# Second stage of a two-stage kernel: centred output weights, bias by VectorE, squares on ScalarE, last rows stored by group

## Chip, cores and metric
One Trainium2 chip, one core. The metric is the device time of one launch in microseconds (us), as the median of several executions.

## What is computed
```python
x = x + layernorm(attn(layernorm(x)))     # stage 1: gated complex linear recurrence
x = x + layernorm(ffn(layernorm(x)))      # stage 2
def ffn(x):                               # x: 8192 rows of 512, all float32
    shared = (silu(x @ sw1 + sb1) * (x @ sw3 + sb3)) @ sw2 + sb2      # hidden width 1024
    for k in range(2):                                                # TOPK
        e = (token * 11 + k * 7919) % 8                               # expert by row number
        out += gelu(x @ w1[e] + b1[e]) @ w2[e] + b2[e]                # hidden width 512
    return (shared + out / 2) / 2
def layernorm(x): return (x - mean(x)) / sqrt(var(x) + 1e-5)
```
The two experts of a row depend on its number modulo 8 alone: rows of residue class q need experts q and q + 1 of a rotated list. The last layernorm removes the mean of each row of the output, so a constant that is added to a whole row has no effect on the result.

## The kernel before, in words
`phase_a` is the first stage: 16 tiles of 512 rows, written to a scratch tensor `x1`. `phase_b` is the second, and the change lies there. Each engine has its own queue, written out in program order; semaphores tie the queues together.

**Stage 2, order of the work.** `steps` runs 16 steps m = 2q + hf: 8 residue classes q (`NQ`), two halves hf of 512 rows each. A step has 16 units (`UN`): 4 of the old expert, 8 of the shared network (two products each, `sw1` and `sw3`), 4 of the new expert. For each unit k TensorE makes `hidden(k)` (12 matmuls of 128x512, 24 for a shared unit, L1246 to L1251): a float32 product is three fp32r products of a high and a low part. ScalarE applies GELU or SiLU (L1362, L1371) and copies the result as `hid_hi` (L1388), VectorE makes `hid_lo` (L1466), and TensorE adds the unit into four output banks, `output(k)` (12 matmuls, L1300 to L1302, three for each bank of 128 rows). `output(k-1)` stands behind `hidden(k)` in TensorE's queue. Around the last unit TensorE also transposes the next step's normalised rows; ScalarE and VectorE split them (`xt_high` L1342, `xt_low` L1443), and the next step's `hidden(0)` waits for `xt_low(3)`.

**Bias.** At k = 0 each output bank is started by a matmul (L1299) of `bsel` (six rows of 1 or 0.5) and `brow` (the three bias rows, high and low). `bias_rows_high` (ScalarE) and `bias_rows` (VectorE, L1477) make `brow` once for each q, from a small load; two memsets of GpSimd clear the pads.

**End of a step** (`y_stat`, `norm_y`, `y_normalise`, `y_add`). For each of the four banks: VectorE takes statistics (L1483, L1486), GpSimd computes scale and offset in four small operations (L1188 to L1194), ScalarE applies them in PSUM (L1399), VectorE adds the residual rows (L1490). This runs beside the next step's first units; bank j is asked for again by `output(0)` of that step. SP then stores 512 rows (1 MB) and loads the next. After the last step it is the end of the kernel: one store of 1 MB (L1179).

**Weights.** Each 128x512 piece is loaded into one of four ring slots `stage` (L1115), copied high by ScalarE (`pieces_high`, L1354) and split low by VectorE (`pieces_low`, L1450), which frees the slot. `w2` pieces are scaled by 0.5 on the way. In the first step 36 pieces are split, so many behind each unit (`cuts`), and TensorE waits for counts of them (L1313); pieces 0 to 3 (`w1`) are split at the end of `phase_a` (L993). In the second half of each later q but the last, 8 pieces of a new expert are split behind units 5 to 12.

Of the kernel before, what the change touches and what calls it, by code (L numbers as in the profile page):

```python
# [58 lines left out]
class Shared:  # L59
# [3 lines left out]
    def __init__(self, nc, ctx):  # L63
# [26 lines left out]
        self.bsel_raw = sb("bsel_raw", [6, P])  # L90
        self.low_rows = sb("low_rows", [6, 1])
# [13 lines left out]
        self.piece_lo_done = sem("f_piece_lo_done")  # L105
        self.x_bn_done = sem("f_x_bn_done")
# [7 lines left out]
        self.brow_loaded = sem("f_brow_loaded")  # L114
# [8 lines left out]
def ffn_bias_rows(shared):  # L123
    return shared.xn[0:6, 3]
# [11 lines left out]
def phase_a(nc, d, shared, NT=NT):  # L136
    with ExitStack() as ctx:  # L137
# [158 lines left out]
        def _(sp_):  # L296
# [44 lines left out]
            for dst, src in ((shared.bsel_raw, "bsel"), (shared.low_rows, "low_rows"), (shared.b_s1, "b_s1"),  # L341
                             (shared.b_s3, "b_s3"), (shared.b_r1, "b_r1")):
                sp_.dma_start(dst[:], d[src]).then_inc(shared.consts_loaded, 16)
# [3 lines left out]
            brow_raw = ffn_bias_rows(shared)  # L347
            for at in (0, 3):
                sp_.dma_start(brow_raw[at:at + 1, :], d["b_s2"]).then_inc(shared.consts_loaded, 16)
                sp_.dma_start(brow_raw[at + 1:at + 3, :], d["b_r2"][0:2]).then_inc(shared.brow_loaded, 16)  # L350
# [372 lines left out]
        def _(dve):  # L723
# [271 lines left out]

            dve.wait_ge(xres_loaded, 16 * NT)


def phase_b(nc, d, shared, NQ=NE):


    with ExitStack() as ctx:
# [19 lines left out]
        brow_raw = ffn_bias_rows(shared)  # L1022
        brow_hi = sb("brow_hi", [6, D], F32R)
        brow = sb("brow", [P, D], F32R)
        bsel_raw, low_rows = shared.bsel_raw, shared.low_rows
        bsel = sb("bsel", [P, P], F32R)
# [3 lines left out]
        y_bn, y_mv, y_sc = shared.y_bn, shared.y_mv, shared.y_sc  # L1030
# [7 lines left out]
        brow_loaded = shared.brow_loaded  # L1038
        pads_zeroed = sem("f_pads_zeroed")
        bsel_done = sem("f_bsel_done")  # L1040
        brow_hi_done = sem("f_brow_hi_done")
        brow_done = sem("f_brow_done")
# [16 lines left out]
        y_bn_done = sem("f_y_bn_done")  # L1059
# [3 lines left out]
        y_normed = sem("f_y_normed")  # L1063
# [22 lines left out]
        def expert_pieces(slot):  # L1086
            return ([(w1_hi[:, slot, k], w1_lo[:, slot, k], 1.0) for k in range(KC)]
                    + [(w2_hi[:, slot, k], w2_lo[:, slot, k], 0.5) for k in range(KC)])

        def shared_pieces(half):  # L1090
            at = slice(half * 512, (half + 1) * 512)
            return ([(sw1_hi[:, k, at], sw1_lo[:, k, at], 1.0) for k in range(KC)]
                    + [(sw3_hi[:, k, at], sw3_lo[:, k, at], 1.0) for k in range(KC)]
                    + [(sw2_hi[:, k], sw2_lo[:, k], 1.0) for k in range(half * KC, half * KC + KC)])

        FIRST = expert_pieces(0) + shared_pieces(0) + shared_pieces(1) + expert_pieces(1)
        NF = len(FIRST)

        def pieces_after(m, q, hf, par, k):
# [13 lines left out]
        def _(sp):  # L1113
# [12 lines left out]
            def of_shared(half, k):  # L1126
                if k < 2 * KC:
# [20 lines left out]
            def step(m, q, hf, par):  # L1148
# [14 lines left out]
                if hf == 0 and not (isinstance(q, int) and q == NQ - 1):  # L1163

                    sp.wait_ge(brow_done, q + 1)
                    after_wait(sp)
                    rows = d["b_r2"][q + 1:q + 3] if isinstance(q, int) else d["b_r2"][bass.ds(q + 1, 2)]
                    for at in (0, 3):
                        sp.dma_start(brow_raw[at + 1:at + 3, :], rows).then_inc(brow_loaded, 16)
# [8 lines left out]
            sp.wait_ge(x2_ready, G * 2 * NQ)  # L1178
            sp.dma_start(ffn_rows(d["out"], NQ - 1, 1), x1[:, 1]).then_inc(x2_stored[1], 16)  # L1179
            for k in range(2):  # L1180
                sp.wait_ge(x2_stored[k], 16 * NQ)

        @block.gpsimd
        def _(pool):
# [50 lines left out]
        def _(pe):  # L1235
# [43 lines left out]
            def output(m, q, par, k, js=range(G)):  # L1279
# [7 lines left out]
                pe.wait_ge(hid_lo_done, UN * m + k + 1)  # L1287
                for j in js:
                    at = slice(j * P, (j + 1) * P)
                    bank = psum[:, OUT0 + j, :]  # L1290
                    if k == 0:

                        wait(pe, x2_ready, G * (m - 1) + j + 1)
                        if j == 0:
                            pe.wait_ge(brow_done, q + 1)
# [3 lines left out]
                        pe.matmul(bank, bsel[:], brow[:], start=True, stop=False)  # L1299
                    pe.matmul(bank, hid_hi[:, k % 2, at], w_hi, start=False, stop=False)  # L1300
# [7 lines left out]
            def step(m, q, hf, par):  # L1308
                pe.wait_ge(xt_lo_done, G * (m + 1))
                for k in range(UN):  # L1310
                    if first(m) and k in (0, 4, 8, 12):

                        pe.wait_ge(piece_lo_done, {0: KC, 4: 20, 8: 32, 12: 40}[k])  # L1313
# [5 lines left out]
                    if first(m) and k == 1:  # L1319
                        pe.wait_ge(piece_lo_done, 2 * KC)  # L1320
                        pe.wait_ge(bsel_done, 1)
# [13 lines left out]
        def _(act):  # L1335
# [10 lines left out]
            def pieces_high(m, q, hf, par, k):  # L1346
                for n, (w_hi, _, scale) in pieces_after(m, q, hf, par, k):
                    slot = n % RING if isinstance(n, int) else (k - 5) % RING
                    turn = n // RING if isinstance(n, int) else 2 * q + (NF + k - 5) // RING
# [76 lines left out]
        def _(dve):  # L1426
# [95 lines left out]
            for j in range(G):  # L1522
                y_stat(2 * NQ - 1, j)
# [60 lines left out]
```

## Time and profile before
| | |
|---|---|
| median of 3 executions | 2823.57 us (2822.76 to 2823.81) |
| the profiled execution, its own time | 2822.48 us |
| its span, first to last instruction | 2820.7 us |
| mean granted TensorE clock | 0.991 |
| TensorE busy | 2752.7 us, 98% of the span |
| VectorE, ScalarE, GpSimd busy | 1456.3, 1302.5, 243.0 us |
| stage 2 | from 1019.8 us on, steps of 111.83 us |

A time in the rows is us from the start of the span. In a timeline row stand the start, the length, engine and line, the operation, output and inputs, and in brackets how long the engine was idle before it and what released it. Rows that follow one another with the same line are merged: a row with x4 is four instructions. Matmuls overlap: each is listed with its whole latency.

### The profile page before, as it was taken

How to read it: one execution, taken by the hardware profiler on the slowest of the kernel's cores; microseconds unless marked ns; L12 is line 12 of the kernel's file. 1: busy time of each engine (PE TensorE's matmuls, PEld its weight loads, DVE VectorE, ACT ScalarE, POOL GpSimd, SP SyncE). 2: the span in 40 equal slices, each digit the busy share in tenths (PEclk: the TensorE clock that was granted, in tenths of full speed). 3: DMA queues.
4: the chain of work that ended last, by engine and by line, in shares of the span. 5: the costliest groups of instructions: out<-in, count | busy, mean ns of one | idle time of the engine just before them, and what ended most of it. 6: DMA issues, size and time to landing. Idle time of an engine off the chain costs nothing.

```text
span 2820.7 us, 29480 instructions
## 1 busy us (share of the span) xinstructions
PE 2752.7 (98%) x11136; PEld 2056.1 (73%) x11136; DVE 1456.3 (52%) x1546; ACT 1302.5 (46%) x2017; POOL 243.0 (9%) x446
## 2 busy tenths in 40 slices
PE   6899999999999899999999999999999999999998
PEld 4466555666555458888888888888888888888887
DVE  6999999999999963332232222222322223233222
ACT  7878888888887632331331322322223223133122
POOL 0100001100001100010010100100100001001000
PEclk9999999999999899999999999999999999999999
DMA  3011111112110241100100100100010010011000
GB/s 128 15 45 67 67 45 45 45 59 74 45 45 30 84 133 38 60 31 1 53 20 19 49 12 31 45 16 31 26 35 31 1 60 30 1 56 34 1 15 16
DMA packets 57856, 115.43 MB, mean 41 GB/s; under 512 B 3947, under 2 KB 4081, under 8 KB 57493
## 3 DMA queue, kind: packets, MB, share of 16 engines
q1 hardware_dynamic: 57748, 113.96, 11.6%
q8 instruction: 72, 1.18, 0.2%
q14 instruction: 36, 0.29, 0.0%
HBM read 80.40 MB, written 33.55 MB: 40 GB/s over the span
## 4 chain that ended last, share of the span: by engine, by line
PE 63%; DVE 0%; DMA 0%; POOL 0%; ACT 0%; issue 0%; POOLq 0%; DVEq 0%; ACTq 0%
PE psum L1248 12%; PE psum L1250 12%; PE psum L1249 12%; PE psum L1302 8%; PE psum L1300 8%; PE psum L1301 8%; PE psum L1242 1%; PE psum L1299 0%; DMA stage<-in_sw 0%; DVE sw_lo L1450 0%; DVE rows L1498 0%; DVE w_lo L1450 0%; POOL y_sc L1192 0%; ACT sw_hi L1354 0%; ACT psum L1399 0%
## 5 line engine op out<-in xcount | busy, mean ns | idle before, releaser
L1466 DVE TENSOR_TENSOR hid_lo<-psum,hid_hi 128x512 fp32r<-128x512 f32 x256 | 177.0, 691 | 553.6 <-ACT hid_hi L1388 553.5
L1459 DVE SCALAR_TENSOR_TENSOR psum<-psum,b_s,xn 128x512 f32<-128x512 f32 x128 | 97.2, 759 | 689.1 <-PE psum L1250 687.7
L489 PE MATMUL psum<-wout,h 128*128 128x512 f32 x960 | 422.2, 595 | 5.5 <-DVE xt_lo L740 5.5
L1248 PE MATMUL psum<-xt_hi,sw_hi 128*128 128x512 f32 x1024 | 398.5, 389 | 0.2 <-DVE sw_lo L1450 0.2
L1250 PE MATMUL psum<-xt_hi,sw_lo 128*128 128x512 f32 x1024 | 398.3, 389 | 0.0
L1249 PE MATMUL psum<-xt_lo,sw_hi 128*128 128x512 f32 x1024 | 398.3, 389 | 0.0
L489 PEld LDWEIGHTS psum<-wout,h 128*128 128x128 f32 x960 | 181.7, 190 | 229.1 <-issue 219.7
L1388 ACT ACTIVATE hid_hi<-psum 128x512 fp32r<-128x512 f32 x256 | 153.2, 598 | 363.6 <-DVE psum L1459 359.6
L1362 ACT ACTIVATE xn<-psum,b_s 128x512 f32<-128x512 f32 x128 | 88.3, 690 | 460.3 <-PE psum L1250 460.3
L463 PE MATMUL psum<-xt_hi,w_hi 128*128 128x512 f32 x512 | 234.0, 457 | 13.1 <-DVE xt_lo L740 9.9
L1371 ACT ACTIVATE psum<-psum,b_r 128x512 f32<-128x512 f32 x128 | 84.5, 660 | 317.3 <-PE psum L1250 316.0
L1248 PEld LDWEIGHTS psum<-xt_hi,sw_hi 128*128 128x128 f32 x1024 | 192.2, 188 | 40.5 <-DVE sw_lo L1450 0.6
L1250 PEld LDWEIGHTS psum<-xt_hi,sw_lo 128*128 128x128 f32 x1024 | 192.2, 188 | 39.9
L1249 PEld LDWEIGHTS psum<-xt_lo,sw_hi 128*128 128x128 f32 x1024 | 192.2, 188 | 39.9
L1248 PE MATMUL psum<-xt_hi,w_hi 128*128 128x512 f32 x512 | 202.3, 395 | 1.8 <-PEq L137 1.5
L465 PE MATMUL psum<-xt_hi,w_lo 128*128 128x512 f32 x512 | 202.8, 396 | 0.0
L464 PE MATMUL psum<-xt_lo,w_hi 128*128 128x512 f32 x512 | 202.2, 395 | 0.0
L1300 PE MATMUL psum<-w_hi,hid_hi 128*128 128x512 f32 x512 | 201.9, 394 | 0.0
L1302 PE MATMUL psum<-w_hi,hid_lo 128*128 128x512 f32 x512 | 199.7, 390 | 0.0
L1301 PE MATMUL psum<-w_lo,hid_hi 128*128 128x512 f32 x512 | 199.4, 389 | 0.0
L1249 PE MATMUL psum<-xt_lo,w_hi 128*128 128x512 f32 x512 | 199.3, 389 | 0.0
L1250 PE MATMUL psum<-xt_hi,w_lo 128*128 128x512 f32 x512 | 199.2, 389 | 0.0
(172 smaller groups left out, 4685.7 us busy)
## 6 DMA issues: line engine op xcount, KB each, us to landing
rows<-in_x SPq DMA_DIRECT2D x32, 1024.0 KB, 5.7
stage<-in_w SPq DMA_DIRECT2D x72, 256.0 KB, 3.3
x_rows<-rows SPq DMA_DIRECT2D x16, 1024.0 KB, 4.3
rows<-x_rows SPq DMA_DIRECT2D x16, 1024.0 KB, 5.6
out_rows<-rows SPq DMA_DIRECT2D x16, 1024.0 KB, 4.2
stage<-in_sw SPq DMA_DIRECT2D x24, 256.0 KB, 3.4
h<-in_w_in SPq DMA_DIRECT2D x1, 2048.0 KB, 10.4
wout<-in_w_out SPq DMA_DIRECT2D x1, 2048.0 KB, 12.4
```

The lines of the kernel that those rows point to most:

```text
L463: pe.matmul(bank, w_hi, xt_hi[:, kc], start=(kc == 0), stop=False)
L464: pe.matmul(bank, w_hi, xt_lo[:, kc], start=False, stop=False)
L465: mm = pe.matmul(bank, w_lo, xt_hi[:, kc], start=False, stop=(kc == KC - 1))
L489: mm = pe.matmul(bank, h[:, k // KC, k % KC, j * P:(j + 1) * P], wout[:, k], start=(k == 0 and not bias_first), stop=(k == HC - 1 and bias ...
L1248: pe.matmul(bank, w_hi[:, kc, at], xt_hi[:, kc], start=(kc == 0), stop=False)
L1249: pe.matmul(bank, w_hi[:, kc, at], xt_lo[:, kc], start=False, stop=False)
L1250: mm = pe.matmul(bank, w_lo[:, kc, at], xt_hi[:, kc], start=False, stop=(kc == KC - 1))
L1300: pe.matmul(bank, hid_hi[:, k % 2, at], w_hi, start=False, stop=False)
L1301: pe.matmul(bank, hid_hi[:, k % 2, at], w_lo, start=False, stop=False)
L1302: mm = pe.matmul(bank, hid_lo[:, k % 2, at], w_hi, start=False, stop=(k == UN - 1))
L1388: act.activation(hid_hi[:, k % 2], bank, ACT.Copy).then_inc(hid_hi_done, 1)
L1466: dve.tensor_tensor(hid_lo[:, k % 2], bank, hid_hi[:, k % 2].bitcast(F32), ALU.subtract).then_inc(hid_lo_done, 1)
```

## The change
- The bias matmuls and all that made their operands are removed. `output(0)` starts the banks with its own first product.
- `centre_pieces` (VectorE) takes from each row of a `w2` or `sw2` piece its mean (and applies the 0.5) before the piece is split; for the first four `w2` pieces at the end of `phase_a`. ScalarE waits for the centred piece.
- `bias_of` (VectorE, after unit 6 of the first half of each q) adds up the three biases in a [128, 512] tile and takes off their mean. The rows come by three loads of 256 KB that repeat one row on all partitions, then one for each q.
- `y_bias` (VectorE) adds it to each output bank at the end of a step; `y_bias(0)` stands between `xt_low(1)` and `xt_low(2)`.
- `y_squares` (ScalarE) sums the squares of each bank; GpSimd makes the scale of it in two operations; `y_add` applies scale and residual in one. The statistics and ScalarE's normalising pass are gone.
- In the first step the pieces are spread differently (`cuts`), and TensorE waits for `sw2` and `w2` pieces in `output`, not in `hidden`.
- The last 512 rows are stored in four parts of 128.

```diff
+def centre_pieces(dve, shared, pieces):
+    done = pieces[0][3]
+    for i, (slot, turn, scale, _) in enumerate(pieces):
+        dve.wait_ge(shared.piece_loaded[slot], 16 * (turn + 1))
+        wait(dve, shared.piece_mean, done)
+        dve.bn_stats(shared.y_bn[:, i], shared.stage[:, slot]).then_inc(shared.piece_bn_done, 1)
+    for i in range(len(pieces)):
+        dve.wait_ge(shared.piece_bn_done, done + i + 1)
+        wait(dve, shared.piece_centred, done)
+        after_wait(dve)
+        dve.bn_aggr(shared.y_mv[:, i], shared.y_bn[:, i]).then_inc(shared.piece_mean, 1)
+    for i, (slot, turn, scale, _) in enumerate(pieces):
+        dve.wait_ge(shared.piece_mean, done + i + 1)
+        after_wait(dve)
+        dve.tensor_scalar(shared.stage[:, slot], shared.stage[:, slot], shared.y_mv[:, i, 0:1], scale,
+                          ALU.subtract, ALU.mult).then_inc(shared.piece_centred, 1)
...
+            sp_.dma_start(ffn_shared_bias(shared), d["b_s2"].to_broadcast([P, D])).then_inc(shared.bias_loaded, 16)
...
+            centre_pieces(dve, shared, [(k, 1, 0.5, 0) for k in range(KC)])
             dve.wait_ge(xres_loaded, 16 * NT)
...
-                cuts = [KC, 8, 12, 16, 20, 23, 26, 29, 32, 34, 36, 38, 40, 40, 40, 40, 40, 40]
+                cuts = [KC, 8, 12, 16, 18, 20, 23, 26, 29, 31, 33, 36, 36, 38, 40, 40, 40, 40]
...
+            for k in range(2):
+                sp.dma_start(b_ex[:, k], d["b_r2"][k:k + 1].to_broadcast([P, D])).then_inc(bias_loaded, 16)
             for n in range(2 * KC, NF):
...
+                if hf == 0 and q > 0:
+                    sp.wait_ge(y_biased, G * m)
+                    sp.dma_start(b_ex[:, (q + 1) % 2], d["b_r2"][q + 1:q + 2].to_broadcast([P, D])).then_inc(
+                        bias_loaded, 16)
...
-            sp.wait_ge(x2_ready, G * 2 * NQ)
-            sp.dma_start(ffn_rows(d["out"], NQ - 1, 1), x1[:, 1]).then_inc(x2_stored[1], 16)
+            for j in range(G):
+                sp.wait_ge(x2_ready, G * (2 * NQ - 1) + j + 1)
+                sp.dma_start(ffn_rows(d["out"], NQ - 1, 1)[:, j], x1[:, 1, j]).then_inc(x2_stored[1], 16)
...
-                    scales(y_mv[:, j:j + 1], y_sc[:, :, j:j + 1], y_small, 3 * (G * m + j), y_scaled, 4 * EPS)
-            pool.memset(bsel[:].bitcast(F32), 0.0).then_inc(pads_zeroed, 1)
-            pool.memset(brow[:].bitcast(F32), 0.0).then_inc(pads_zeroed, 1)
+                    wait(pool, x2_ready, G * (m - 1) + j + 1)
+                    after_wait(pool)
+                    pool.tensor_scalar(y_sc[:, 0, j:j + 1], y_ss[:, j:j + 1], 1.0 / D, 4 * EPS,
+                                       ALU.mult, ALU.add).then_inc(y_small, 1)
+                    pool.wait_ge(y_small, G * m + j + 1)
+                    pool.tensor_tensor(y_sc[:, 0, j:j + 1], y_sc[:, 0, j:j + 1], neg_half[:, 0:1],
+                                       ALU.pow).then_inc(y_scaled, 1)
...
                 pe.wait_ge(hid_lo_done, UN * m + k + 1)
+                if first(m) and k in (0, 4, 8, 12):
+                    pe.wait_ge(piece_lo_done, {0: 2 * KC, 4: 20, 8: 32, 12: 40}[k])
...
-                        if j == 0:
-                            pe.wait_ge(brow_done, q + 1)
-                        pe.matmul(bank, bsel[:], brow[:], start=True, stop=False)
-                    pe.matmul(bank, hid_hi[:, k % 2, at], w_hi, start=False, stop=False)
+                    pe.matmul(bank, hid_hi[:, k % 2, at], w_hi, start=(k == 0), stop=False)
...
-                        pe.wait_ge(piece_lo_done, {0: KC, 4: 20, 8: 32, 12: 40}[k])
+                        pe.wait_ge(piece_lo_done, {0: KC, 4: 16, 8: 28, 12: 36}[k])
...
-            def y_normalise(m, js):
-                for j in js:
-                    act.wait_ge(y_scaled, G * m + j + 1)
-                    bank = psum[:, OUT0 + j, :]
-                    act.activation(bank, bank, ACT.Identity, bias=y_sc[:, 1, j:j + 1],
-                                   scale=y_sc[:, 0, j:j + 1]).then_inc(y_normed, 1)
+            def y_squares(m):
+                act.wait_ge(prod_done, (HS // P) * (m + 1))
+                for j in range(G):
+                    act.wait_ge(y_biased, G * m + j + 1)
+                    wait(act, y_scaled, G * (m - 1) + j + 1)
+                    if j == G - 1:
+                        act.wait_ge(y_stats, G * m + 1)
+                    act.activation((gate, xn[:, 0], xn[:, 1], gate)[j], psum[:, OUT0 + j, :], ACT.Square,
+                                   accum_out=y_ss[:, j:j + 1]).then_inc(y_stats, 1)
...
             def step(m, q, hf, par):
                 if not first(m):
-                    y_normalise(m - 1, (0,))
+                    y_squares(m - 1)
                 for k in range(UN):
                     activate(m, q, k)
                     hidden_high(m, k)
-                    if k == 0 and not first(m):
-                        y_normalise(m - 1, (1, 2, 3))
                     pieces_high(m, q, hf, par, k)
...
+            def bias_of(q):
+                b, b_next = b_ex[:, q % 2], b_ex[:, 1 - q % 2]
+                dve.wait_ge(bias_loaded, 16 * (3 + q))
+                dve.scalar_tensor_tensor(b, b, 0.5, b_sh, ALU.mult, ALU.add).then_inc(bias_small, 1)
...
+            def y_bias(m, q, j):
                 bank = psum[:, OUT0 + j, :]
+                dve.wait_ge(bias_done, q + 1)
                 dve.wait_ge(out_done, G * m + j + 1)
+                dve.tensor_tensor(bank, bank, b_ex[:, q % 2], ALU.add).then_inc(y_biased, 1)
 
             def y_add(m, hf, j):
-                dve.wait_ge(y_normed, G * m + j + 1)
-                dve.tensor_tensor(x1[:, hf, j], psum[:, OUT0 + j, :], x1[:, hf, j], ALU.add).then_inc(x2_ready, 1)
+                dve.wait_ge(y_scaled, G * m + j + 1)
+                dve.scalar_tensor_tensor(x1[:, hf, j], psum[:, OUT0 + j, :], y_sc[:, 0, j:j + 1], x1[:, hf, j],
+                                         ALU.mult, ALU.add).then_inc(x2_ready, 1)
...
                 if not first(m):
-                    for j in range(G):
-                        y_stat(m - 1, j)
-                    y_add(m - 1, prev, 0)
+                    for j in range(G - 1):
+                        y_add(m - 1, prev, j)
                 for k in range(UN):
                     product(m, k)
                     hidden_low(m, k)
                     if k == 0 and not first(m):
-                        for j in range(1, G):
-                            y_add(m - 1, prev, j)
+                        y_add(m - 1, prev, G - 1)
                     pieces_low(m, q, hf, par, k)
-                    if k == 4 and hf == 1 and not is_last(m):
-                        bias_rows(q + 1)
+                    if k == 6 and hf == 0:
+                        bias_of(q)
...
                 if not is_last(m):
-                    xt_low(m + 1, range(G))
+                    xt_low(m + 1, (0, 1))
+                    y_bias(m, q, 0)
+                    xt_low(m + 1, (2, 3))
+                else:
+                    y_bias(m, q, 0)
+                for j in range(1, G):
+                    y_bias(m, q, j)
```

## Rows read from the trace of the kernel before

**Rows 1.** Windows, one step: length, busy us by engine, PEclk, DMA share, GB/s.
```profile
core 0: us, PE busy (x) PEld busy (x) DVE busy (x) ACT busy (x) POOL busy (x), PEclk, DMA share, GB/s
...
1359.00:1471.00 112.00, 111.98 (x503) 92.51 (x502) 33.60 (x58) 32.52 (x51) 8.82 (x24) 1.00 0.12 38
```

**Rows 2.** Waits of TensorE, the two for stage 2's data: total us, times, longest.
```profile
PE psum L1299 <- DVE hid_lo L1466: 2.5, 1, 2.5
...
PE psum L1248 <- DVE sw_lo L1450: 0.2, 1, 0.2
```

**Rows 3.** Timeline of TensorE, output(0) of a late step, first and seventeenth start.
```profile
2706.17 0.39 PE L1299 MATMUL psum<-brow,bsel 128*128 128x512 f32 x1
...
2709.80 0.39 PE L1248 MATMUL psum<-xt_hi,w_hi 128*128 128x512 f32 x1
```

**Rows 4.** Timeline of TensorE, border of two steps: bank 0 ends, last, first matmul.
```profile
2697.23 0.40 PE L1302 MATMUL psum<-w_hi,hid_lo 128*128 128x512 f32 x1
...
2700.20 0.40 PE L1302 MATMUL psum<-w_hi,hid_lo 128*128 128x512 f32 x1
2700.62 0.51 PE L1248 MATMUL psum<-xt_hi,w_hi 128*128 128x512 f32 x1
```

**Rows 5.** Timeline of VectorE, same border: xt_low(2), xt_low(3), hid_lo(0).
```profile
2698.74 0.69 DVE L1443 TENSOR_TENSOR xt_lo<-psum,xt_hi 128x512 fp32r<-128x512 f32 x1 [1.20 <-ACT xt_hi L1342]
2699.87 0.69 DVE L1443 TENSOR_TENSOR xt_lo<-psum,xt_hi 128x512 fp32r<-128x512 f32 x1 [0.45 <-ACT xt_hi L1342]
...
2705.04 0.69 DVE L1466 TENSOR_TENSOR hid_lo<-psum,hid_hi 128x512 fp32r<-128x512 f32 x1 [0.41 <-ACT hid_hi L1388]
```

**Rows 6.** Timeline of ScalarE, same border: GELU of unit 0.
```profile
2703.71 0.66 ACT L1371 ACTIVATE psum<-psum,b_r 128x512 f32<-128x512 f32 x1
```

**Rows 7.** Timeline of ScalarE in stage 1: Exp's table load, then Square.
```profile
960.80 1.28 ACT L638 ACT_TABLE_LOAD   x1
...
965.05 0.60 ACT L665 ACTIVATE tanh_x<-psum 128x512 f32<-128x512 f32 x1
```

**Rows 8.** Timeline, all engines, between the stages and opening of stage 2.
```profile
1006.72 2.48 DVE L993 TENSOR_TENSOR w_lo<-stage,w_hi 128x512 fp32r<-128x512 f32 x4
...
1018.29 0.60 ACT L665 ACTIVATE tanh_x<-psum 128x512 f32<-128x512 f32 x1 [1.03 <-PE psum L535]
...
1021.28 0.74 DVE L1477 SCALAR_TENSOR_TENSOR brow<-brow_hi,low_rows,xn 6x512 fp32r<-6x512 f32 x1 [12.09 <-ACT brow_hi L1393]
...
1024.36 2.71 DVE L1498 SCALAR_TENSOR_TENSOR rows<-psum,y_sc,rows 128x512 f32<-128x512 f32 x4
...
1028.02 0.47 PE L1299 MATMUL psum<-brow,bsel 128*128 128x512 f32 x1 [2.52 <-DVE hid_lo L1466]
```

**Rows 9.** Timeline of VectorE in stage 1: eight `w_out` pieces centred.
```profile
37.46 4.82 DVE L807 BATCH_NORM_STATS2 cross<-wout 128x6 f32<-128x512 f32 x8
...
42.76 3.21 DVE L813 TENSOR_SCALAR wout<-wout,cross 128x512 f32<-128x512 f32 x8
```

**Rows 10.** Timeline, first step: hid_lo(12) on VectorE, output(12) on TensorE.
```profile
1114.00 0.69 DVE L1466 TENSOR_TENSOR hid_lo<-psum,hid_hi 128x512 fp32r<-128x512 f32 x1 [5.98 <-ACT hid_hi L1388]
...
1116.58 0.39 PE L1300 MATMUL psum<-w_hi,hid_hi 128*128 128x512 f32 x1
```

**Rows 11.** Timeline, the end: last matmul, GpSimd on bank 3, last store.
```profile
2810.21 0.39 PE L1302 MATMUL psum<-w_hi,hid_lo 128*128 128x512 f32 x1
...
2813.32 0.19 POOL L1188 TENSOR_SCALAR y_sc<-y_mv 128x1 f32<-128x1 f32 x1
...
2813.74 0.54 POOL L1192 TENSOR_TENSOR y_sc<-y_sc,neg_half 128x1 f32<-128x1 f32 x1
...
2816.09 0.38 SPq L1179 DMA_DIRECT2D out_rows<-rows  x1
```

**Rows 12.** DMA issues: KB each, median us from issue to landing.
```profile
stage<-in_w SPq DMA_DIRECT2D x72, 256.0 KB, 3.3
...
rows<-x_rows SPq DMA_DIRECT2D x16, 1024.0 KB, 5.6
out_rows<-rows SPq DMA_DIRECT2D x16, 1024.0 KB, 4.2
```

More of the change, by code:

```diff
@@ L340, in _ @@
                     shared.piece_loaded[k], 16)
[L341 to L342 removed]
+            for dst, src in ((shared.b_s1, "b_s1"), (shared.b_s3, "b_s3"), (shared.b_r1, "b_r1")):
                 sp_.dma_start(dst[:], d[src]).then_inc(shared.consts_loaded, 16)
@@ L1086, in expert_pieces @@
         def expert_pieces(slot):
-            return ([(w1_hi[:, slot, k], w1_lo[:, slot, k], 1.0) for k in range(KC)]
+            return ([(w1_hi[:, slot, k], w1_lo[:, slot, k], None) for k in range(KC)]
                     + [(w2_hi[:, slot, k], w2_lo[:, slot, k], 0.5) for k in range(KC)])
@@ L1097, in phase_b, with centred_to @@
         NF = len(FIRST)
+        scales = [p[2] for p in FIRST] + [None] * KC + [0.5] * KC
+        def centred_to(n):
+            ext = n - NF + 1
+            count = sum(x is not None for x in scales[:min(n + 1, NF)])
+            return count + (ext // 8 * KC + max(0, ext % 8 - KC) if ext > 0 else 0)
         def pieces_after(m, q, hf, par, k):
             if first(m):
-                cuts = [KC, 8, 12, 16, 20, 23, 26, 29, 32, 34, 36, 38, 40, 40, 40, 40, 40, 40]
+                cuts = [KC, 8, 12, 16, 18, 20, 23, 26, 29, 31, 33, 36, 36, 38, 40, 40, 40, 40]
                 return [(n, FIRST[n]) for n in range(cuts[k + 1], cuts[k + 2])]
@@ L1347, in pieces_high @@
                 for n, (w_hi, _, scale) in pieces_after(m, q, hf, par, k):
-                    slot = n % RING if isinstance(n, int) else (k - 5) % RING
-                    turn = n // RING if isinstance(n, int) else 2 * q + (NF + k - 5) // RING
-                    act.wait_ge(piece_loaded[slot], 16 * (turn + 1))
+                    slot, turn = n % RING, n // RING
+                    if scale is None:
+                        act.wait_ge(piece_loaded[slot], 16 * (turn + 1))
+                    else:
+                        act.wait_ge(piece_centred, centred_to(n))
                     if not first(m):
                         act.wait_ge(out_unit_done, (UN - 1) * m + KC)
-                    act.activation(w_hi, stage[:, slot], ACT.Copy, scale=scale).then_inc(piece_hi_done, 1)
+                    act.activation(w_hi, stage[:, slot], ACT.Copy).then_inc(piece_hi_done, 1)
             def activate(m, q, k):
@@ L1422, in _ @@
             steps(act, step)
-            y_normalise(2 * NQ - 1, range(G))
+            y_squares(2 * NQ - 1)
         @block.vector
@@ L1446, in pieces_low @@
             def pieces_low(m, q, hf, par, k):
-                for n, (w_hi, w_lo, scale) in pieces_after(m, q, hf, par, k):
-                    slot = n % RING if isinstance(n, int) else (k - 5) % RING
+                pieces = pieces_after(m, q, hf, par, k)
+                centred = [(n % RING, n // RING, scale, centred_to(n) - 1)
+                           for n, (_, _, scale) in pieces if scale is not None and n >= 2 * KC]
+                if centred:
+                    centre_pieces(dve, shared, centred)
+                for n, (w_hi, w_lo, _) in pieces:
                     dve.wait_ge(piece_hi_done, n + 1)
-                    dve.scalar_tensor_tensor(w_lo, stage[:, slot], scale, w_hi.bitcast(F32), ALU.mult,
-                                             ALU.subtract).then_inc(piece_lo_done, 1)
+                    dve.tensor_tensor(w_lo, stage[:, n % RING], w_hi.bitcast(F32),
+                                      ALU.subtract).then_inc(piece_lo_done, 1)
             def product(m, k):
@@ L1518, in step @@
                 if not is_last(m):
-                    xt_low(m + 1, range(G))
+                    xt_low(m + 1, (0, 1))
+                    y_bias(m, q, 0)
+                    xt_low(m + 1, (2, 3))
+                else:
+                    y_bias(m, q, 0)
+                for j in range(1, G):
+                    y_bias(m, q, j)
             steps(dve, step)
-            for j in range(G):
-                y_stat(2 * NQ - 1, j)
             for j in range(G):
```

93 lines of the change are left out of this document (32 added, 61 removed).

## The prediction

> **What bounds the kernel now.** I read the table of stretches first [rows 1]: one step of the second stage (there are 16, one for each group of 512 rows) keeps TensorE busy for 111.98 of 112.00 us at the full clock, level 1.00, which is 2.4 GHz. Then the list of TensorE's waits inside that stage [rows 2]: apart from its opening it waits 2.5 us for the first `hid_lo` and 0.2 us for a weight piece. So in the steady steps the order of matmuls is the time, and VectorE, ScalarE and GpSimd work in its shadow. What the change takes off TensorE counts in full; what it adds elsewhere counts only where TensorE would have to wait. That leaves three places to look at: the border between steps, the first step (where weights are split and loaded), and the end after the last matmul.
>
> **Bias matmuls removed.** Each step has 4 bias matmuls (L1299), one for each output bank, 64 in all. From the bias matmul of bank 0 to the first matmul behind output(0) sixteen matmuls start in 3.63 us [rows 3], 0.227 us from start to start (the listed 0.39 us is pipelined). 64 x 0.227 = **14.5 us**, 0.91 per step, all of it on the path as long as nothing else arrives late. By the Trainium skill, "TensorE: Matmul & The Clock Gate", on back-to-back matmuls, a warm 512-column matmul starts every 512/2.4 + 2.5 = 215.8 ns; by an estimate from that page the term would be 13.8 us, and the row, 11 ns longer, is what I use.
>
> **Border between steps.** TensorE's last start of a step is at 2700.20 and the next step's first at 2700.62 [rows 4], 0.42 where 0.23 would be nominal: it already waits about 0.19 us for xt_lo(3), which VectorE ends at 2700.5 [rows 5]. Anything that delays that costs directly, 15 times. The change puts y_bias(0) ahead of xt_low(2). Its release is the end of bank 0's last matmul, 2697.23 + 0.40 = 2697.63 [rows 4]; a tensor-tensor of this size on a PSUM bank takes 0.69 [rows 5], so it ends near 2698.4, and xt_low(2) starts at 2698.74 because of ScalarE. Slack 0.35, cost nothing; were that cover gone, xt_low(3) has another 0.44 of idle before it.
> Then the chain that frees the banks. y_bias(1..3) follow xt_low(3) at about 0.62 each and end near 2702.4. ScalarE is free when xt_lo(3) starts, 2699.87 [rows 5], does squares 0 and 1 behind y_bias, and ends square 3 at 2702.5 + 0.6 + 0.2 for the accumulator, near 2703.2. The GELU of unit 0 needs its 12 matmuls, so it could start at about 2703.5, and starts at 2703.71 today [rows 6]: the four squares fit ahead of it, with 0.3 us left. hid_lo(0) runs today at 2705.04 to 2705.73 [rows 5]; three y_adds of about 0.7 now stand ahead of it in VectorE's queue, the third waits for GpSimd's scale near 2703.8 and ends near 2704.5, so it is in time. output(0) begins at 2706.17 [rows 3]. y_add(3) ends near 2706.3, and bank 3 is asked for at 2706.17 + 9 x 0.227 = 2708.2. No wait, so 14.5 stands. The lower bound for the border is a gain of 0.19 x 15 = 2.9 (the bubble gone), the upper a loss of 0.3 x 15 = 4.5 (every slack I count short by 0.3).
> Square on ScalarE could need another function table than GELU. The nearest rows say no: after the load for Exp at 960.80 the Square of L665 runs at 965.05 with no load between [rows 7], and Copy already runs beside both GELU and SiLU without one. So I take nothing.
>
> **Opening of the first step.** Today VectorE makes the bias row from 1021.28, then four w2 splits until 1024.36, four residual adds until 1027.07, then hid_lo(0), and TensorE goes on at 1028.02 [rows 8]. The bias row takes 0.7 of that, and ScalarE starts its w2 copies behind two small copies and GpSimd's two memsets, which go too (0.9, an estimate: the block begins at about 1019.7 and the first copy needs 0.6). The same queue starts some 1.6 us sooner. **1.6 us**. The next wait, for piece 20 ahead of hidden(4), 0.2 to 0.35 us [rows 2], goes too: the change asks there for piece 16 only, and for 20 after hidden(5), 13 us later. **0.3 us**.
> Centring costs VectorE, for the eight `w_out` pieces of the first stage, 37.46 to 45.97 [rows 9]: statistics 0.60 and subtraction 0.40 for each and little between, 1.06 per piece; for two pieces with their waits 2.1. The four w2 pieces are centred at the end of the first stage, where VectorE ends at 1009.2 and ScalarE's last squares, 1018.29 and on, hold the border [rows 8]: the loads are issued by 1009.6 and land 3.3 us later, + 4.3 is 1017.2, covered; if that cover were gone it would cost up to 4.3. Pieces 16 to 19 (after units 2 and 3) are now due behind hidden(5), covered. The three 256 KB bias loads on SP's queue stand ahead of the wait for the first ring slot, the later ones behind the x loads; none blocks a piece. bias_of, five operations and about 3 us of VectorE, comes after unit 6 in a gap of 6 us; product(7) may slip by 0.6 in the first step, with over 3 us of slack behind it.
> Pieces 38 and 39 are the **new wait**. They are centred after hid_lo(12), which ends at 1114.6 [rows 10]; + 2.1 centring = 1116.7, then the second ScalarE copy with its handover 0.7 and the second split 0.7, so 1118.2 to 1118.4, while output(12) would begin at 1116.58 [rows 10] and now asks for piece 40. TensorE waits **1.8 us**, once; queued behind on VectorE is hid_lo(13), which is not due before output(13). Bounds 0.8 (centring overlaps the copies) and 3. In the eight-piece refills of later steps one piece is centred for each unit (1.3 us in a gap of 6), and nobody asks for them before the next pair of steps. Cost nothing.
>
> **The end.** Today the last matmul ends at 2810.21 + 0.39 = 2810.6 and the store goes out at 2816.09 [rows 11]: GpSimd takes four operations in turn for each bank, then ScalarE and VectorE one each. After: y_bias(3) 0.7, square 0.6 + 0.2, GpSimd's two operations 0.19 + 0.54 with gaps of 0.2, y_add 0.73, hand-overs of 0.1 each: 3.3 to 3.7 us, store near 2814.2. Gain 1.9. The last store is 256 KB instead of 1 MB. Stores of 1 MB land in 4.2 us, loads of 1 MB in 5.6 and of 256 KB in 3.3 [rows 12]; bounds for the small store are 4.2 - 2.3 = 1.9 and 3.3, and I take 2.4, nearer the row that is a store: 1.8 more. **3.7 us**, bounds 2.5 and 4.7.
>
> **Sum.** 14.5 + 1.6 + 0.3 - 1.8 + 3.7 = 18.3 us. The profiled execution took 2822.48 us (span 2820.7 and 1.8 around it) and would take 2804.2; it lies 1.1 under the median 2823.57, so as a median I say **2805.2**.
>
> **Rivals.** (a) *The border slips.* y_bias(0) or the squares come late and part of the 0.91 per step turns into a wait for xt_lo or hid_lo. For it: xt_lo(3) is already last there [rows 4]. Against: the slacks above. At 0.3 us a border, 2809.7. (b) *The first step's weights come late.* Slots are held longer by centring and the loads bunch with the two 1 MB transfers; 4 us more wait before units 8 or 12, 2809.2. Against: deadlines were moved back by the change itself. (c) *Slower: the table is swapped at each border.* If Square is not in GELU's set, each of the 15 borders gets two loads of 1.28 [rows 7], and the end one. The first hides mostly in ScalarE's idle time after 2699.87; the second, ahead of the GELU, is exposed for about 1.0, since ScalarE has 0.3 left. That gives 15 + 1.3 back and 2821.5; with both exposed, 38.5 + 1.3 and 2845. The kernel is slower from 1.15 us exposed a border on; I put it at 2833. Against: Square after Exp without a load. The Trainium skill, "ScalarE: Activation LUTs", on what a table load costs, gives about 2.66 us with its drain; an estimate from that is nearer the upper end, while this trace has the next activation 1.29 us behind the load. (d) *The change doesn't shorten the step*, because TensorE's spacing is set by something I don't see: 2822. Against: no idle time in [rows 1].
>
> **How the numbers follow.** Forecast 0.72, (a) 0.12, (b) 0.08, (c) 0.04, (d) 0.04. A difference under 0.2% (5.6 us) could not be told from none here. Faster: forecast, (a) and (b), which lie 14 us under the median: 0.92. Within: (d), 0.04. Slower: (c), 0.04. The range: downwards the border bubble and the end's better bound, 2805.2 - 2.9 - 1.0, 2801; upwards (a) and (b) with the worse bounds of the end and the wait, 2811.
>
> **What the profile after would show.** Right: no L1299; steps of 110.9 us; ScalarE's four squares with no table load between them and the GELU; one TensorE wait for a weight split near unit 12 of the first step, of 1 to 3 us; the first wait for `hid_lo` under 1.2 us; from last matmul to last store under 3.9 us. Wrong: steps longer than 111.1 with a wait for xt_lo, or 30 more table loads; a wait at the border between the stages because of centring; or several waits for pieces in the first step.

## The result, and the profile after

The kernel after takes **2807.03 us** (median of 4 runs, 2806.56 to 2807.84) against 2823.69 before (4 runs, 2822.76 to 2824.45): 16.7 us less, ratio 0.9942, 95% interval 0.993 to 0.9955. The prediction was 2805.2 in a range of 2801 to 2811, 1.8 us less than measured. The profiled execution took 2806.85 us, its span is 2805.1 (before 2822.48 and 2820.7).

The page of the kernel after, total busy time of the engines and DMA issues:

```profile
PE 2742.3 (98%) x11072; PEld 2046.3 (73%) x11072; DVE 1522.5 (54%) x1646; ACT 1297.0 (46%) x2072; POOL 222.3 (8%) x316
...
stage<-in_w SPq DMA_DIRECT2D x72, 256.0 KB, 3.4
out_rows<-rows SPq DMA_DIRECT2D x15, 1024.0 KB, 4.2
```

The 64 matmuls are gone from PE, VectorE has 66 us more and GpSimd 21 us less to do, and neither number says anything about the time: that is read where TensorE starts and waits. First a steady step, as in [rows 1], one group of 512 rows (length, busy us by engine, PEclk, DMA share, GB/s):

```profile
core 0: us, PE busy (x) PEld busy (x) DVE busy (x) ACT busy (x) POOL busy (x), PEclk, DMA share, GB/s
1358.50:1469.40 110.90, 110.88 (x497) 91.59 (x497) 37.81 (x65) 32.18 (x54) 7.49 (x17) 1.00 0.11 39
```

TensorE is still never idle. From the second step's first matmul (1136.59) to the last step's (2689.66) 14 steps pass, 110.93 us each; before they took 111.84 (1134.93 to 2700.62). That is 0.90 per step. From the second step's start to the last matmul it is 1661.76 us instead of 1675.28: 13.5 us in the 15 steps behind the first.

The border, TensorE: the last matmul of a step, the first two of the next, and output(0)'s first, as in [rows 4] and [rows 3]:

```profile
2689.24 0.40 PE L1327 MATMUL psum<-w_hi,hid_lo 128*128 128x512 f32 x1
2689.66 0.50 PE L1273 MATMUL psum<-xt_hi,w_hi 128*128 128x512 f32 x1
2689.99 0.40 PE L1274 MATMUL psum<-xt_lo,w_hi 128*128 128x512 f32 x1
...
2695.22 0.39 PE L1325 MATMUL psum<-w_hi,hid_hi 128*128 128x512 f32 x1
```

VectorE at the same border, as [rows 5]: y_bias(0), xt_low(2) and (3), three y_adds, hid_lo(0):

```profile
2686.77 0.70 DVE L1509 TENSOR_TENSOR psum<-psum,b_ex 128x512 f32<-128x512 f32 x1 [0.21 <-PE psum L1327]
2687.77 0.69 DVE L1459 TENSOR_TENSOR xt_lo<-psum,xt_hi 128x512 fp32r<-128x512 f32 x1 [0.30 <-ACT xt_hi L1364]
2688.91 0.69 DVE L1459 TENSOR_TENSOR xt_lo<-psum,xt_hi 128x512 fp32r<-128x512 f32 x1 [0.45 <-ACT xt_hi L1364]
...
2691.31 2.21 DVE L1513 SCALAR_TENSOR_TENSOR rows<-psum,y_sc,rows 128x512 f32<-128x512 f32 x3
...
2694.08 0.69 DVE L1486 TENSOR_TENSOR hid_lo<-psum,hid_hi 128x512 fp32r<-128x512 f32 x1 [0.56 <-ACT hid_hi L1412]
```

And ScalarE there: the last of the four squares with its accumulator, then the GELU of [rows 6]:

```profile
2691.44 0.60 ACT L1422 ACTIVATE xn<-psum 128x512 f32<-128x512 f32 x1
2691.93 0.19 ACT L1422 ACTIVATION_READ_ACCUMULATOR xn<-psum 128x1 f32 x1
2692.76 0.66 ACT L1395 ACTIVATE psum<-psum,b_r 128x512 f32<-128x512 f32 x1 [0.63 <-PE psum L1275]
```

y_bias(0) ends at 2687.47 and xt_low(2) starts 0.30 later, for ScalarE's sake: the new operation lies in a gap. xt_low(3) ends at 2689.60 and TensorE goes on at 2689.66, 0.42 from start to start, as before. There is no table load between the squares and the GELU (stage 2 has 33 loads before and after, where GELU and SiLU change within a step), and the GELU, 3.10 us into the step, waited for TensorE, not for the squares (before it came at 3.09).

What did change is in the first step. TensorE, at its opening and around unit 12:

```profile
1020.75 0.47 PE L1273 MATMUL psum<-xt_hi,w_hi 128*128 128x512 f32 x1 [1.54 <-PEq L158]
...
1027.16 0.50 PE L1325 MATMUL psum<-w_hi,hid_hi 128*128 128x512 f32 x1 [0.73 <-DVE hid_lo L1486]
...
1114.13 0.39 PE L1275 MATMUL psum<-xt_hi,w_lo 128*128 128x512 f32 x1
1116.53 0.64 PE L1325 MATMUL psum<-w_hi,hid_hi 128*128 128x512 f32 x1 [2.01 <-DVE w_lo L1470]
1116.97 0.63 PE L1326 MATMUL psum<-w_lo,hid_hi 128*128 128x512 f32 x1
...
1119.53 0.63 PE L1326 MATMUL psum<-w_lo,hid_hi 128*128 128x512 f32 x1
...
1120.25 0.40 PE L1325 MATMUL psum<-w_hi,hid_hi 128*128 128x512 f32 x1
```

VectorE ahead of that wait: hid_lo(12), the two pieces centred (statistics, subtraction), their split:

```profile
1111.79 0.69 DVE L1486 TENSOR_TENSOR hid_lo<-psum,hid_hi 128x512 fp32r<-128x512 f32 x1 [2.08 <-ACT hid_hi L1412]
1112.39 1.27 DVE L135 BATCH_NORM_STATS2 y_bn<-stage 128x6 f32<-128x512 f32 x2
...
1113.90 0.88 DVE L144 TENSOR_SCALAR stage<-stage,y_mv 128x512 f32<-128x512 f32 x2
...
1115.09 1.29 DVE L1470 TENSOR_TENSOR w_lo<-stage,w_hi 128x512 fp32r<-128x512 f32 x2 [0.30 <-ACT w_hi L1378]
```

And the windows of the same stretch (columns as above; the granted clock is the third from the right):

```profile
1112.00:1114.00 2.00, 2.00 (x11) 1.65 (x10) 1.95 (x6) 0.00 (x0) 0.00 (x0) 1.00 0.00 0
...
1116.00:1118.00 2.00, 1.47 (x4) 1.22 (x5) 1.07 (x2) 0.72 (x2) 0.00 (x0) 0.67 0.00 0
1118.00:1120.00 2.00, 2.00 (x7) 1.54 (x6) 0.00 (x0) 0.00 (x0) 0.00 (x0) 0.50 0.00 0
...
1122.00:1124.00 2.00, 2.00 (x11) 1.65 (x10) 0.00 (x0) 0.06 (x1) 0.00 (x0) 1.00 0.00 0
```

The predicted wait is there, once, 2.01 us (2.17 over the usual spacing: 1114.13 to 1116.53 less 0.227). Behind it comes something the prediction did not have: the granted clock is at level 0.50, 1.2 GHz, and the matmuls start 0.43 us apart (1116.53 to 1119.53, seven spacings in 3.00) instead of 0.227. PE counts as fully busy there, 2.00 of 2.00; only the count (x7 instead of x11), the lengths of 0.63 and the clock column tell.

The end, to be held against [rows 11]: last matmul, the y_adds, GpSimd's last operation, the four stores:

```profile
2798.35 0.39 PE L1327 MATMUL psum<-w_hi,hid_lo 128*128 128x512 f32 x1
...
2799.45 3.10 DVE L1513 SCALAR_TENSOR_TENSOR rows<-psum,y_sc,rows 128x512 f32<-128x512 f32 x4
...
2800.22 2.69 SPq L1201 DMA_DIRECT2D out_rows<-rows  x4
...
2801.23 0.54 POOL L1240 TENSOR_TENSOR y_sc<-y_sc,neg_half 128x1 f32<-128x1 f32 x1
```

From the last matmul's start to the end of the span it is 6.75 us, before 10.49: 3.74 gained, in two parts. The last store is issued some 4.2 us behind that start instead of 5.9, and it needs about 2.5 us to the end instead of 4.6.

**The sum in the trace.** Later steps +13.52; first step 115.84 instead of 115.14, so -0.70; the end +3.74; and stage 2 starts at 1020.75 instead of 1019.79, -0.96. Together 15.6, the difference of the spans. The last term is not put down to the change, as that start scatters by as much from execution to execution: it lay at 1020.69 in another profile of the kernel before and at 1019.95 in another of the kernel after, and between 1019.49 and 1021.37 in the experiments.

### The profile page after: what moved, and what is told of

Same layout as the page of the kernel before. It is cut to its first block, busy times and chain, and to the rows that moved or that the text cites. A ratio compares the mean times of both kernels' runs of the same rounds, so it can differ in the third digit from the quotient of the medians.

```text
span 2805.1 us, 29564 instructions
## 1 busy us (share of the span) xinstructions
PE 2742.3 (98%) x11072; PEld 2046.3 (73%) x11072; DVE 1522.5 (54%) x1646; ACT 1297.0 (46%) x2072; POOL 222.3 (8%) x316
## 4 chain that ended last, share of the span: by engine, by line
PE 63%; DVE 0%; issue 0%; ACT 0%; POOL 0%; POOLq 0%; DVEq 0%; ACTq 0%
PE psum L1273 12%; PE psum L1274 12%; PE psum L1275 12%; PE psum L1325 8%; PE psum L1327 8%; PE psum L1326 8%; PE psum L1267 1%; DVE w_lo L1470 0%; DVE rows L1521 0%; ACT w_hi L1378 0%; POOL y_sc L1240 0%; DVE y_bn L135 0%; DVE rows L1513 0%; DVE psum L1509 0%; ACT psum L1395 0%
```

## The experiments

Theory of the miss: the wait for piece 40 costs its idle time and, behind it, some 1.7 us at level 0.50. Rivals: the first step is longer for another reason (loads, VectorE), or the 0.91 per step is not all there. But for the last run, each time below is a median over several executions, with the kernel before executed beside them on the same chip.

**The kernel after once more.**

> The changed kernel once more, on the chip of the runs beside it. Theory A (the wait at unit 12 of the first step costs twice: 2.0 us idle, then 1.8 us because TensorE runs at level 0.5 for 9 matmuls) expects the same two rows again, wait 1.9 to 2.1 us and a window at level 0.50 behind it, and a gain of 16 to 17.5 us over before. Theory B (the low clock was a chance of that one execution) expects level 1.00 there and 17.5 to 18.5 us. For stage 1: if its 0.96 us more is a matter of the single execution, the start of stage 2 lies elsewhere in this profile than 1020.75, by up to 1 us; if the changed addresses cause it, it lies at 1020.75 again.

Measured: 2806.81 us (2806.3 to 2808.07), before 2822.61, ratio 0.9945 (0.9931 to 0.9958). The wait is 2.00 us, the windows behind it are at 0.50 and 0.67 again. The reading repeats.

**Weight pieces one unit earlier in the first step**, so that pieces 38 and 39 are split before output(12) asks for them:

```diff
-cuts = [KC, 8, 12, 16, 18, 20, 23, 26, 29, 31, 33, 36, 36, 38, 40, 40, 40, 40]
+cuts = [KC, 8, 12, 16, 18, 20, 23, 26, 29, 31, 33, 36, 38, 40, 40, 40, 40, 40]
```

> Pieces 36 and 37 split after unit 10 and 38 and 39 after unit 11, one unit earlier each. Theory A expects no TensorE wait for a weight piece at unit 12, no low clock behind it, and 3.8 us less than the changed kernel (2.0 + 1.8). Theory B expects 2.0 less. A rival (VectorE is then too full after unit 10, where the row statistics stand too) expects a later product(11) by about 1 us and a new wait at hidden(12) or output(11), so less than 2 us gained.

Measured: 2803.2 us (2802.47 to 2804.01), ratio 0.9932 (0.9918 to 0.9945), 3.6 under the kernel after measured beside it (2806.81). The first step takes 111.99 instead of 115.82 us, 3.83 less, and 2.17 + 1.65 is what the wait and the clock add up to. The same stretch, windows:

```profile
1112.00:1114.00 2.00, 2.00 (x10) 1.65 (x10) 0.28 (x1) 0.00 (x0) 0.00 (x0) 1.00 0.00 0
...
1116.00:1118.00 2.00, 2.00 (x11) 1.65 (x10) 0.15 (x1) 0.00 (x0) 0.00 (x0) 1.00 0.00 0
```

No wait and no fall of the clock. VectorE had room for it: the last x statistics, product(11) directly behind them, and the split of pieces 38 and 39, now one unit earlier:

```profile
1100.98 2.46 DVE L1449 BATCH_NORM_STATS2 x_bn<-rows 128x6 f32<-128x512 f32 x4
...
1103.65 0.76 DVE L1479 SCALAR_TENSOR_TENSOR psum<-psum,b_s,xn 128x512 f32<-128x512 f32 x1
...
1108.46 1.29 DVE L1470 TENSOR_TENSOR w_lo<-stage,w_hi 128x512 fp32r<-128x512 f32 x2 [0.31 <-ACT w_hi L1378]
```

This takes both costs away at once and can't tell them apart. The next run can.

**The wait filled with matmuls.** Nine matmuls into a bank that the next unit writes afresh, ahead of the wait, in about the time of the wait:

```diff
 if first(m) and k in (0, 4, 8, 12):
+    if k == 12:
+        for n in range(9):
+            pe.matmul(psum[:, 0, :], w1_hi[:, 0, 0, 0:P], xt_hi[:, 0], start=True, stop=True)
     pe.wait_ge(piece_lo_done, {0: 2 * KC, 4: 20, 8: 32, 12: 40}[k])
```

> Nine matmuls of 128x512 whose result nobody reads are put ahead of TensorE's wait for piece 40 in output(12) of the first step, 9 x 0.227 = 2.04 us, as long as the wait. Theory A (idle time let the clock fall) expects output(12) to start where it starts in the changed kernel, 95.8 us into stage 2, at level 1.00, and 1.8 us less in all. Theory C (the slow matmuls come from something else at that place, as traffic of VectorE and ScalarE) expects the same 0.427 us spacing behind the wait and no difference.

Measured: 2805.7 us (2804.96 to 2806.58), 1.1 under the kernel after measured beside it, where 1.8 was expected; ratio 0.994 (0.9927 to 0.9954). The spreads of the two overlap (2806.3 to 2808.07 for the kernel after), so what the filling is worth is read from the traces. In the trace the nine fillers, then output(12):

```profile
1113.83 2.20 PE L1317 MATMUL psum<-xt_hi,w_hi 128*128 128x512 f32 x9
1115.90 0.50 PE L1328 MATMUL psum<-w_hi,hid_hi 128*128 128x512 f32 x1
```

and the window behind:

```profile
1116.00:1118.00 2.00, 2.00 (x10) 1.66 (x10) 0.69 (x1) 0.21 (x1) 0.00 (x0) 1.00 0.00 0
```

output(12) begins 95.68 us into the stage, where it began at 95.78 in the kernel after: the weights are no earlier, TensorE only did not stand still. The level stays at 1.00 and the first step takes 1.65 us less (114.17 for 115.82). That is the price of the clock by itself. The Trainium skill, "TensorE: Matmul & The Clock Gate", on the clock gate, says that the gate follows how busy the array has recently been; the trace agrees: with TensorE kept busy through the 2.0 us, the level behind stays at 1.00.

**The first product doubled**, which puts one matmul for each bank back in the place of the bias matmul:

```diff
+if k == 0:
+    pe.matmul(bank, hid_hi[:, k % 2, at], w_hi, start=True, stop=True)
 pe.matmul(bank, hid_hi[:, k % 2, at], w_hi, start=(k == 0), stop=False)
```

> The first product of each output bank is made twice, the second time starting the bank anew, so 64 matmuls stand again where the bias matmuls stood; nothing else changes. If those 64 were worth 14.5 us, this costs 14.5 us over the changed kernel, steps of 111.84 us again, and about 2821.5 in all. If part of them lay in the shadow of a wait at the border (the rival of the slipping border), it costs less, and steps stay under 111.6.

Measured: 2820.72 us, before 2823.2, ratio 0.999 (0.9981 to 0.9999), 13.9 over the kernel after by their medians, for an expected 14.5. Steps are 111.86 us long (first matmuls of three steps at 1246.49, 1358.36 and 1470.23), 0.93 longer than in the kernel after. The 64 matmuls cost about what they were said to, and nothing else of the change shortens a steady step. Its ten executions lie in two groups, three at 2818.9 to 2819.3 and seven at 2820.3 to 2821.2. The profiled one is of the lower group, and shows this:

```profile
1116.18 0.47 PE L1327 MATMUL psum<-w_hi,hid_hi 128*128 128x512 f32 x1 [2.00 <-DVE w_lo L1472]
```

```profile
1117.00:1119.00 2.00, 2.00 (x11) 1.65 (x10) 0.12 (x1) 0.00 (x0) 0.00 (x0) 1.00 0.00 0
```

The same wait of 2.00 us, and this time no fall. The groups are some 1.7 us apart, the price just measured; that the upper group are the executions whose clock fell is a guess. One execution has a trace, and the mean clocks on record (0.991 and 0.992, in both groups) do not tell them apart.

**One store of 1 MB at the end, as before:**

```diff
-for j in range(G):
-    sp.wait_ge(x2_ready, G * (2 * NQ - 1) + j + 1)
-    sp.dma_start(ffn_rows(d["out"], NQ - 1, 1)[:, j], x1[:, 1, j]).then_inc(x2_stored[1], 16)
+sp.wait_ge(x2_ready, G * 2 * NQ)
+sp.dma_start(ffn_rows(d["out"], NQ - 1, 1), x1[:, 1]).then_inc(x2_stored[1], 16)
...
```

> The last 512 rows are stored as before, 1 MB in one transfer. If the small last store is worth its measured landing times (2.1 against 4.1 us), this costs 2.0 us, last issue to end 4.6 us instead of 2.5. The rival (the four stores queue behind one another, so the end is set by the 1 MB in all) expects less than 0.7.

Measured: 2809.17 us (2806.94 to 2809.77), ratio 0.9947 (0.9934 to 0.9961), 2.4 over the kernel after (2806.81). The last issue:

```profile
2802.77 0.38 SPq L1200 DMA_DIRECT2D out_rows<-rows  x1
```

The span ends at 2807.4, 4.63 us behind it, instead of about 2.5: the split is worth 2.1. The issue itself is 4.24 us behind the last matmul's start (2798.53), as in the kernel after, so the split brings nothing forward; the other 1.6 of the end are the shorter chain.

**The two transposes together,** which puts those of block 3 one bank's three matmuls (0.68 us) earlier, and xt_lo(3) with them:

```diff
-    transposes(m + 1, (2,))
-output(m, q, par, UN - 1, (1,))
-if not is_last(m):
-    transposes(m + 1, (3,))
-output(m, q, par, UN - 1, (2, 3))
+    transposes(m + 1, (2, 3))
+output(m, q, par, UN - 1, (1, 2, 3))
```

> The transposes of row groups 2 and 3 stand together behind bank 0 of the last unit, so that xt_low(3) ends 0.6 to 0.7 us earlier. If the 0.19 us bubble at each of the 15 borders is the wait for xt_low(3), it goes: steps of 110.74 us, 2.9 us less than the changed kernel. If the bubble is a cost of the border itself (a change from output to hidden), nothing changes, within 0.5.

Measured: 2802.69 us (2801.58 to 2802.78), ratio 0.9925 (0.9912 to 0.9939), 4.1 under the kernel after (2806.81). The border:

```profile
1247.39 0.39 PE L1327 MATMUL psum<-w_hi,hid_lo 128*128 128x512 f32 x1
1247.61 0.39 PE L1273 MATMUL psum<-xt_hi,w_hi 128*128 128x512 f32 x1
1247.84 0.39 PE L1274 MATMUL psum<-xt_lo,w_hi 128*128 128x512 f32 x1
```

0.22 from start to start instead of 0.42: the bubble is gone, and steps are 110.62 us. That is 0.31 less, 0.11 more than the bubble. The other 0.11 stands one matmul further on: behind the bubble the second matmul of the step starts 0.33 after the first (2689.66 to 2689.99 in the kernel after), and here 0.23. So a border cost 0.30, not the 0.19 of the wait alone, and 15 steps of 0.31 are 4.7 us. The edit also saves one turn from matmuls of 512 columns to transposes and back, but that is worth nothing measurable: behind a group of transposes the first matmul starts 0.03 after the last transpose and the next 0.31 later, together 0.34, which is one usual spacing of each kind (0.11 and 0.23). The wait at unit 12 and the low clock behind it are still there.

**Both edits,** the pieces one unit earlier and the transposes together.

> Pieces one unit earlier and transposes together. The two lie at different places, so their gains should add: 3.8 + 2.9 = 6.7 us under the changed kernel, about 2800.2. If the second does nothing, as under the rival there, 3.8 and 2803.1.

Measured: 2798.8 us (2798.57 to 2799.69), ratio 0.9913 (0.99 to 0.9927): 8.0 under the kernel after, and TensorE waits for no weight piece. The two gains, 3.6 and 4.1, add up to 7.7, near that. It is the fastest kernel of this case.

**The kernel before without its bias matmuls,** the removal alone:

```diff
-    pe.matmul(bank, bsel[:], brow[:], start=True, stop=False)
-pe.matmul(bank, hid_hi[:, k % 2, at], w_hi, start=False, stop=False)
+pe.matmul(bank, hid_hi[:, k % 2, at], w_hi, start=(k == 0), stop=False)
```

> The kernel before with its 64 bias matmuls left out (the bias of the output is then missing from the result) and nothing else changed. The part alone should give 14.5 us: steps of 110.93 us instead of 111.83, 2808.7 in all. The rival of the slipping border expects output(0), now asked for 0.23 to 0.9 us earlier at each bank, to wait for the old long chain of statistics, scale and normalising, whose last y_add ended 0.2 us before bank 3 was wanted: steps of 111.0 to 111.3. Stage 1 is untouched here, so the start of stage 2 is a second sample for the kernel before.

Measured: 2810.61 us (2809.16 to 2813.91), before 2822.76, ratio 0.9956 (0.9942 to 0.997): 12.2 us, not 14.5. The profiled execution is the slowest of the five, 2813.91, 3.3 over their median, and the only one with a mean clock of 0.988 (the others 0.990 or 0.991); what follows is its account, and the other four are likely to have lost less. Its later steps are about 110.96, near the 110.93 they should be. The first is longer, 119.55 instead of 115.14. TensorE there (the last matmul of an output, then hidden(4)), ScalarE, and the windows:

```profile
1041.53 0.39 PE L1301 MATMUL psum<-w_hi,hid_lo 128*128 128x512 f32 x1
1044.69 0.79 PE L1248 MATMUL psum<-xt_hi,sw_hi 128*128 128x512 f32 x1 [2.77 <-DVE sw_lo L1449]
```

```profile
1043.28 0.63 ACT L1353 ACTIVATE sw_hi<-stage 128x512 fp32r<-128x512 f32 x1 [2.60 <-DMA stage<-in_sw]
```

```profile
1044.00:1046.00 2.00, 1.31 (x3) 1.12 (x4) 1.32 (x2) 1.05 (x2) 0.00 (x0) 0.50 0.70 257
1046.00:1048.00 2.00, 2.00 (x6) 1.52 (x6) 0.85 (x2) 1.48 (x3) 0.00 (x0) 0.50 0.39 135
1048.00:1050.00 2.00, 2.00 (x7) 1.52 (x6) 1.14 (x2) 1.70 (x2) 0.00 (x0) 0.50 0.48 152
```

TensorE waits for piece 20, whose load is on its way (ScalarE waited 2.60 for it), and then runs its next matmuls at level 0.50, the same fall at another place. Two things make the wait. Counted from the start of stage 2, TensorE could go on at 21.84 us instead of the 22.85 of the kernel before: 1.0 us, which is the removal's own doing. And the piece is there at 24.77 instead of 23.21: its load was issued 17.4 us into the stage and took 6.0 us to land, against 17.0 and 4.8 in the kernel before, and 16.8 and 4.3 in the second profile of the kernel before, which does not wait there at all. No run shows why this load was the slow one. In the kernel after, hidden(4) asks for piece 16 only and does not wait. By the medians the new due times may carry about 2 us of the change (14.5 less 12.2); no run tries them by themselves.

**All four y_bias behind the last xt_low:**

```diff
-    xt_low(m + 1, (0, 1))
-    y_bias(m, q, 0)
-    xt_low(m + 1, (2, 3))
-else:
-    y_bias(m, q, 0)
-for j in range(1, G):
+    xt_low(m + 1, range(G))
+for j in range(G):
     y_bias(m, q, j)
```

> All four y_bias stand behind xt_low(3). If y_bias(0) has its slack where I counted it (0.35 us ahead of xt_low(2)), taking it away from there changes nothing at xt_low, and the chain that follows is 0.6 us later: squares end near the GELU of unit 0, 0.0 to 0.3 us late, and output(0) has 0.7 us left. So 0 us, within 0.7. The rival (y_bias(0) costs xt_low(3) something, the border's 0.19 us) expects 2 to 3 us less.

Measured: 2807.78 us (2805.17 to 2808.51), ratio 0.9947 (0.9933 to 0.9961). The border is 0.42 as before, steps are 110.95 to 110.97 (110.93 and 110.95 on average in the two profiles of the kernel after), the GELU comes 3.13 us into the step and hid_lo(0) 0.2 later (4.6 us into it instead of 4.4). So y_bias(0) costs nothing where it stands, and behind it would cost at most 0.03 a step. The median is 1.0 over the kernel after's 2806.81, more than the 0.7 that was allowed for, but the spreads overlap. Its profiled execution (2805.17) has the wait of 2.00 at level 1.00, the second without a fall.

**The kernel before once more** (a single execution).

> The kernel before, one look. If the 0.96 us of stage 1 is a matter of single executions, stage 2 begins here between 1019.4 and 1021.4, as in the profiles of the changed kernel and its variants; if the change lengthened stage 1, it begins at 1019.8 or earlier.

Measured: 2822.84 us. Stage 2 starts at 1020.69 instead of 1019.79, which is why that start is left out of the change's account. Its opening wait of 2.4 us is followed by level 1.00. It has no wait for piece 20, and its first step takes 114.56 us instead of 115.14.

## Why the prediction was right, and where it was not

- **Bias matmuls, 14.5.** Right: 0.90 for each of the 15 later steps, 110.93 for a predicted 110.9, and 0.93 back with the first product doubled. Taken alone they gave 12.2, as TensorE then waits for piece 20.
- **Border, no cost.** Right, and for the reason given: y_bias(0) lies in VectorE's gap ahead of xt_low(2) with 0.30 of idle time left, and the squares are done before TensorE releases the GELU. The wait for xt_lo(3), read as the cause of the 0.42, is shown to be it: with the transposes together it falls to 0.22. The bound of 2.9 us put on it was too small: it counted the 0.19 of the wait and not the 0.11 behind it, and the reorder gives 4.1 by the medians and 4.7 by the steps.
- **Opening, 1.6.** Right: the wait for hid_lo(0) fell from 2.52 to 0.73, 1.8 us.
- **Piece 20, 0.3.** Right that the wait is gone. Its worth depends on the execution: of the kernel before's two profiles one waits 0.20 us there and the other not at all. Without the new due times a faster TensorE meets it 1.0 us sooner, and in the one profile of that kernel, with a late load on top, it waits 2.77.
- **New wait at unit 12, "TensorE waits 1.8 us, once".** This step failed. Place, cause and length hold (2.01 us, 2.17 by the starts), the price does not: it was that of the idle time alone. Behind the wait TensorE ran at 1.2 GHz and gave 1.65 us more, shown by filling the wait. The first step up to output(12) is 1.01 us shorter than before (95.78 for 96.79, the wait included), the predicted 1.0 (14.5/16 + 1.6 + 0.3 - 1.8). What lies behind output(12) is 1.7 longer, and makes the step 0.70 longer than before where 1.0 shorter was forecast. Against the second profile of the kernel before (114.56) it is 1.3 longer.
- **End, 3.7.** Right in the sum, 3.74, and nearly in its parts: 1.6 for the chain (predicted 1.9), 2.1 for the store (1.8).
- **The sum.** 18.3 forecast, 18.3 - 1.7 = 16.6 with the clock, 16.7 by the medians. Part of so close a match is luck, as the start of stage 2 alone moved by 1 us between profiles.
- **Rivals.** (a) the border slips: false, 0.42 before and after. (b) weights late: false for the kernel after, whose one wait is the forecast one; true in the profile of the removal alone. (c) the table: false, squares and GELU follow each other without a load, 0.64 us apart. The upper estimate that the prediction took from the Trainium skill's page "ScalarE: Activation LUTs" had no load at a border to apply to; those within the steps take 1.28 us in the profile, and where nothing else held ScalarE (load at 1045.40) the next SiLU starts 1.29 behind the load's start, so that here the measured 1.3 decides. (d) the step not shortened: false.

Left open: why the same wait of 2.0 us is followed by the low level in four profiles (the two of the kernel after, and those with the whole store and with the transposes together) and not in two (first product doubled, y_bias behind).

## What to carry to other kernels

Where TensorE sets the time, a wait has two prices: its idle time, and the matmuls behind it if the granted clock has fallen; look at the clock column and at the lengths of the matmuls behind a wait, since busy time doesn't show it. Work taken off the bound engine brings forward every deadline behind it: check each wait that was barely one. The 0.2 us for a piece here had 1.0 us added by the engine's speed and 1.6 by a load that landed late in that execution, and a wait without slack shows both in full. At the end of a kernel, a store cut by row group pays because its last part is smaller, 2.1 us here; that part was issued no sooner than the whole store, so the chain ahead of it has to be shortened for itself.

## What was not expected of the hardware

- A wait of 2.0 us was followed by level 0.50 in four profiles of six. In the kernel after eight matmuls then started 0.43 us apart, and the fall cost 1.65 us in all. The opening wait of 2.4 to 2.5 us in the kernel before left the level at 1.00.
- A store of 256 KB lands in 2.1 us, one of 1 MB in 4.2: half the time for a quarter of the bytes. Loads take 3.3 for 256 KB and 5.6 for 1 MB in [rows 12], and the load of one and the same 256 KB piece took 4.3, 4.8 and 6.0 us in three profiles.
- A short wait of TensorE costs more than its idle time: behind the 0.19 us at the border the second matmul starts 0.33 us after the first instead of 0.23.
- GpSimd paces the last stage of the end: its pairs of operations for the last three banks start 0.8 us apart, ScalarE's squares 0.7, and the fourth ends at 2801.77, which releases the last y_add.
